# A mixture-of-experts FFN: up-projections in column quarters, gelus over two banks, down-projections by token halves, unrolled chunks

## The edit

An up becomes four matmuls of 32 columns of the weights, into the four partition quarters of its bank, with the same 512 tokens. The four PSUM banks become two tiles of two banks, and one gelu reads both banks (1024 elements). A group's downs are done in two halves of 256 tokens; TensorE's order is now two ups, half the downs of the group before last, two ups, the other half of the last group's. The ring of gelu outputs grows from 8 to 16 tiles. The 17 routing operations and 4 output additions are called one by one after chosen gate operations, instead of in clumps. Parts of the next chunks' projections move across chunk boundaries, and all engines' loops over the chunks are written out.

```diff
-        act_out = env.sb("act_out", [P, 8, CH])
+        act_out = env.sb("act_out", [P, 16, CH])
-        ps_u = [env.psum(f"u{i}") for i in range(4)]
+        ps_u = [env.psum(f"u{i}", 2) for i in range(2)]
...
-        OUT_STEPS = (16, 16, 16, 16, 20, 21, 22, 23)
+        OUT_STEPS = (22, 22, 23, 23, 26, 26, 29, 29)
+        ROUTE_STEPS = (5, 6, 8, 9, *range(10, 21), 21, 22)
+        ROUTE_FIRST = (9, 10, 12, 12, 13, 13, 14, 14, 15, 16, 16, 17, 18, 19, 20, 21, 22)
...
             def gelu(c, i):
-                act.wait_ge(u_ps.sem, u_ps.at(HIDDEN * c + i + 1))
-                act.wait_ge(e_ps.sem, e_ps.at(GROUPS * c + i // 4 - 1))
-                nc.scalar.activation(act_out[:, i % 8, :], ps_u[i % 4][:], ACT.Gelu,
+
+                act.wait_ge(u_ps.sem, u_ps.at(HIDDEN // 2 * c + i // 2 + 1))
+                act.wait_ge(e_ps.sem, e_ps.at(GROUPS * c + i // 4 - 3))
+                nc.scalar.activation(act_out[:, i % 16:i % 16 + 2, :], ps_u[i // 2 % 2][:], ACT.Gelu,
                                      scale=1.0 / (H_SCALE * W_SCALE)).then_inc(gelu_done.sem, 1)
...
-                pe.wait_ge(gelu_done.sem, gelu_done.at(HIDDEN * c + i - 3))
-                pe.matmul(ps_u[i % 4][:], w1[:, e, :], hx[:, h, :], start=True, stop=True).then_inc(u_ps.sem, 1)
-
-            def down(c, n):
+                if i % 2 == 0:
+                    pe.wait_ge(gelu_done.sem, gelu_done.at(HIDDEN // 2 * c + i // 2 - 1))
+                for j in range(4):
+                    rows = slice(HD * j, HD * (j + 1))
+                    ins = pe.matmul(ps_u[i // 2 % 2][rows, i % 2, :], w1[:, e, rows], hx[:, h, :], start=True, stop=True,
+                                    skip_group_check=True)
+                if i % 2 == 1:
+                    ins.then_inc(u_ps.sem, 1)
+
+            def down(c, n, part):
 
                 g = n % G4
-                pe.wait_ge(gelu_done.sem, gelu_done.at(HIDDEN * c + 4 * n + 4))
-                pe.wait_ge(pr_ready.sem, pr_ready.at(GROUPS * c + n - 1))
+                cols = slice(CH // 2 * part, CH // 2 * (part + 1))
+                if part == 0:
+                    pe.wait_ge(gelu_done.sem, gelu_done.at(HIDDEN // 2 * c + 2 * n + 2))
+                    pe.wait_ge(pr_ready.sem, pr_ready.at(GROUPS * c + n - 1))
                 for j in range(4):
-                    ins = pe.matmul(ps_e[n % 2][HD * j:HD * (j + 1), :], w2[:, 4 * g + j, :],
-                                    act_out[:, (4 * n + j) % 8, :], start=True, stop=True, skip_group_check=True)
-                ins.then_inc(e_ps.sem, 1)
+                    ins = pe.matmul(ps_e[n % 2][HD * j:HD * (j + 1), cols], w2[:, 4 * g + j, :],
+                                    act_out[:, (4 * n + j) % 16, cols], start=True, stop=True, skip_group_check=True)
+                if part == 1:
+                    ins.then_inc(e_ps.sem, 1)
...
                 for n in range(GROUPS):
-                    for i in range(4 * n, 4 * n + 4):
+                    for part in (1, 0):
+                        i, m = 4 * n + 2 * (1 - part), n - 1 - part
                         up(c, i)
-                    if n >= 1:
-                        down(c, n - 1)
-                    elif before:
-                        down(c - 1, GROUPS - 1)
+                        up(c, i + 1)
+                        if m >= 0:
+                            down(c, m, part)
+                        elif before:
+                            down(c - 1, GROUPS + m, part)
...
-            body(0, False, True)
-            with pe.Fori(1, CHUNKS - 1) as c:
-                body(c, True, True)
-            body(CHUNKS - 1, True, False)
-            down(CHUNKS - 1, GROUPS - 1)
+            for c in range(CHUNKS):
+                body(c)
+            down(CHUNKS - 1, GROUPS - 2, 1)
+            for part in range(2):
+                down(CHUNKS - 1, GROUPS - 1, part)
```

More of the change, by code:

```diff
@@ L1385, in ffn @@
         u_ps = env.sem("u_ps")
-        gelu_done = env.sem("gelu_done", 4)
-        e_ps = env.sem("e_ps", 2)
+        gelu_done = env.sem("gelu_done", 2)
+        e_ps = env.sem("e_ps", 4)
         pr_ready = env.sem("pr_ready", 8)
@@ L1482, in body @@
                         load_h(c + 1, h - 2)
-                    if before and h in (5, 6):
-                        store_y(c - 1, h - 5)
+                    if before and h in (6, 7):
+                        store_y(c - 1, h - 6)
             sp.wait_ge(gT_stored.sem, gT_stored.at(16))
-            body(0, False, True)
-            with sp.Fori(1, CHUNKS - 1) as c:
-                body(c, True, True)
-            body(CHUNKS - 1, True, False)
+            for c in range(CHUNKS):
+                body(c, c > 0, c + 1 < CHUNKS)
             for n in range(2):
@@ L1526, in _ @@
             low_parts(0)
-            with pool.Fori(0, CHUNKS - 1) as c:
-                body(c, True)
-            body(CHUNKS - 1, False)
+            for c in range(CHUNKS):
+                body(c, c + 1 < CHUNKS)
         @block.vector
@@ L1557, in selected, with less_maximum @@
                 dve.wait_ge(top_step.sem, top_step.at(TOP * c + n))
-            def less_maximum(c):
+            def less_maximum(c, part):
                 logits = ps_f[:].rearrange("p (g e) -> p g e", e=E)
[L1562 to L1579, removed]
-                src = w_rest if n else w
[L1581 to L1596, removed]
+                if part == 0:
+                    dve.wait_ge(logits_ps.sem, logits_ps.at(c + 1))
+                    nc.vector.tensor_reduce(top[:], logits, AX, ALU.max).then_inc(top_step.sem, 1)
+                else:
+                    selected(c, 1)
+                    nc.vector.tensor_tensor(w[:], logits, wide(top[:]), ALU.subtract).then_inc(less_max.sem, 1)
@@ new lines, in softmax @@
+            def softmax(c, part):
+                if part == 0:
+                    dve.wait_ge(exp_done.sem, exp_done.at(c + 1))
+                    nc.vector.tensor_reduce(den[:], w[:], AX, ALU.add).then_inc(top_step.sem, 1)
+                    selected(c, 2)
+                    nc.vector.reciprocal(den[:], den[:]).then_inc(top_step.sem, 1)
+                else:
+                    selected(c, 3)
+                    nc.vector.tensor_tensor(w[:], w[:], wide(den[:]), ALU.mult).then_inc(top_step.sem, 1)
@@ new lines, in choose @@
+            def choose(c, n, part):
+                at = 4 + 6 * n + part
+                src = w_rest if n else w
+                selected(c, at)
+                if part == 0:
+                    nc.vector.tensor_reduce(top[:], src[:], AX, ALU.max).then_inc(top_step.sem, 1)
+                elif part == 1:
+                    nc.vector.tensor_tensor(eq[:], src[:], wide(top[:]), ALU.is_equal).then_inc(top_step.sem, 1)
+                elif part == 2:
+                    nc.vector.tensor_tensor(eq[:], eq[:], rk[:].unsqueeze(1).broadcast_to([P, G, E]), ALU.mult
+                                            ).then_inc(top_step.sem, 1)
+                elif part == 3:
+                    nc.vector.tensor_reduce(top[:], eq[:], AX, ALU.max).then_inc(top_step.sem, 1)
+                elif part == 4:
+                    nc.vector.tensor_tensor(hot[:, n], eq[:], wide(top[:]), ALU.is_equal).then_inc(top_step.sem, 1)
+                else:
@@ L1601, in choose, with make_gates, route @@
                                                    ).then_inc(top_step.sem, 1)
[L1602 to L1610, removed]
+            def make_gates(c, part):
+                selected(c, TOP - 2 + part)
+                if part == 0:
+                    nc.vector.tensor_tensor(eq[:], hot[:, 0], hot[:, 1], ALU.add).then_inc(top_step.sem, 1)
+                else:
+                    dve.wait_ge(gT_ps.sem, gT_ps.at(c))
+                    nc.vector.tensor_tensor(gates[:].rearrange("p t (h e) -> p (t h) e", e=E), eq[:], w[:], ALU.mult
+                                            ).then_inc(top_step.sem, 1)
+            def route(c, s):
+                if s < 2:
+                    less_maximum(c, s)
+                elif s < 4:
+                    softmax(c, s - 2)
+                elif s < 15:
+                    choose(c, (s - 4) // 6, (s - 4) % 6)
+                else:
+                    make_gates(c, s - 15)
             def gate(c, n):
@@ L1626, in evacuate_comb @@
                 nc.vector.tensor_copy(comb[:, q, :], ps_y[:]).then_inc(comb_ready.sem, 1)
[L1628 to L1636, removed]
@@ L1638, in body, with finish @@
-            def body(c, before, more, ahead):
+            def finish(c, n, part):
+                if part == 0:
+                    dve.wait_ge(y_ps.sem, y_ps.at(2 * c + n + 1))
+                    dve.wait_ge(y_stored[n].sem, y_stored[n].at(16 * c))
+                    nc.vector.tensor_tensor(y[:, n, :, :], ps_y[:].rearrange("p (t d) -> p t d", t=2), bob[:], ALU.add
+                                            ).then_inc(y_part.sem, 1)
+                else:
```

(115 more changed lines are left out.)

## What the kernel has to compute

```python
h = x @ Wm + bm
t = h.reshape(bs * L_ * H, HD)                    # 32768 rows of 32
w = jax.nn.softmax(t @ expert_emb, axis=-1)       # 16 experts
topw, topi = jax.lax.top_k(w, 2)
hmid = gelu(einsum('td,edi->tei', t, W1) + b1)    # 128 hidden per expert
eo = einsum('tei,eio->teo', hmid, W2) + b2
sel = take_along_axis(eo, topi[:, :, None], axis=1)
comb = (sel * topw[:, :, None]).sum(axis=1)
out = comb.reshape(bs, L_, d) @ Wo + bo           # then x = x + out
```

## Where the time went without the edit

| | before |
|---|---|
| Median of 3 runs | 1803.4 us (1797.13 to 1812.99) |
| The profiled execution, its own time | 1798.17 us |
| Its span | 1796.4 us |
| PE busy over the span | 1607.0 us (89%) |
| ACT / DVE / POOL busy | 1238.1 / 1215.8 / 415.2 us |
| 1280 to 1375 us (FFN): PE / ACT / DVE / POOL busy | 89.00 / 82.64 / 52.09 / 35.58 of 95 us |
| the same stretch: granted TensorE clock, DMA share | 1.00, 0.55 |
| ScalarE's table load for exp, once a chunk | at 1334.55 us, and four chunks later at 1668.0 us |

### Profiler output for the unedited kernel

How to read it: one execution, slowest core, us unless ns; L and a number is a source line. 1 busy time by engine, 2 the same in 40 slices (tenths; PEclk the granted TensorE clock), 3 DMA queues, 4 the chain that set the end, 5 groups by cost and what they waited for, 6 DMA issues and landing times. The chain is left out here.

```text
span 1796.4 us, 39096 instructions
## 1 busy us (share of the span) xinstructions
PE 1607.0 (89%) x11360; PEld 810.4 (45%) x11360; DVE 1215.8 (68%) x2553; ACT 1238.1 (69%) x2551; POOL 415.2 (23%) x329
## 2 busy tenths in 40 slices
PE   4899999847999999999999983889999999999997
PEld 2566666523565656566665652223232323233222
DVE  6777777745888888888888875273646556473733
ACT  2566666644666666666666643799898988889895
POOL 3333323200000000000000001234334334334343
PEclk8999999978999999999999995999999999999999
DMA  7111111112233333222223313555555555645563
GB/s 226 55 41 37 39 39 38 36 48 59 59 64 77 64 73 73 58 58 58 58 58 69 77 30 72 125 125 124 131 121 133 123 123 122 136 113 133 125 146 71
DMA packets 141961, 153.57 MB, mean 85 GB/s; under 512 B 23331, under 2 KB 90547, under 8 KB 141878
## 3 DMA queue, kind: packets, MB, share of 16 engines
q1 hardware_dynamic: 136086, 146.16, 35.9%
q10 hardware_dynamic: 5792, 6.49, 1.2%
HBM read 87.42 MB, written 10.50 MB: 55 GB/s over the span
## 5 line engine op out<-in xcount | busy, mean ns | idle before, releaser
L1742 ACT ACTIVATE p_act_out<-p_ps_u 128x512 f32<-128x512 f32 x1024 | 519.5, 612 | 69.1 <-PE p_ps_u L1833 63.6
L1620 DVE SCALAR_TENSOR_TENSOR p_pr<-p_ps_e,p_b2c,p_gb 128x512 f32<-128x512 f32 x256 | 189.7, 749 | 312.4 <-PE p_ps_e L1841 239.0
L1833 PE MATMUL p_ps_u<-p_hx,p_w 99*128 99x512 f16 x1024 | 279.1, 385 | 20.3 <-ACT p_act_out L1742 10.2
L1841 PE MATMUL p_ps_e<-p_act_out,p_w 128*32 128x512 f32 x2048 | 274.9, 609 | 14.2 <-DVE p_pr L1620 13.6
L1109 ACT ACTIVATE p_prob<-p_ps_s,p_nmax 128x512 f32<-128x512 f32 x256 | 175.3, 685 | 156.3 <-DVE p_nmax L968 155.5
L1511 POOL TENSOR_TENSOR p_half<-p_pr 128x1024 f32<-128x1024 f32 x64 | 151.2, 2363 | 371.3 <-DVE p_pr L1620 367.2
L965 DVE TENSOR_REDUCE p_smax<-p_ps_s 128x1 f32<-128x512 f32 x256 | 175.9, 687 | 46.2 <-PE p_ps_s L1213 46.2
L363 DVE TENSOR_REDUCE p_nm<-p_ps_s 128x4 bf16<-128x1024 f32 x128 | 157.4, 1230 | 61.7 <-PE p_ps_s L655 61.3
L1833 PEld LDWEIGHTS p_ps_u<-p_hx,p_w 99*128 99x128 f16 x1024 | 91.2, 98 | 239.1 <-ACT p_act_out L1742 163.9
L1056 POOL TENSOR_TENSOR p_kvl<-p_kvT,p_kvh 128x512 f16<-128x512 f32 x32 | 39.5, 1234 | 624.6 <-ACT p_kvh L1088 624.6
L1225 PE MATMUL p_ps_t<-ident,p_prob 128*128 128x128 f32 x1024 | 155.2, 274 | 21.7 <-DVE p_prob L977 19.3
(11 more groups left out here) (187 smaller groups left out, 2607.5 us busy)
## 6 DMA issues: line engine op xcount, KB each, us to landing
p_gb<-gates_t SPq DMA_DIRECT2D x256, 256.0 KB, 5.6
p_ks<-p_kp SPq DMA_DIRECT2D x128, 256.0 KB, 3.6
p_qs<-p_qp SPq DMA_DIRECT2D x128, 64.0 KB, 2.9
p_qs<-p_parts SPq DMA_DIRECT2D x192, 32.0 KB, 2.0
p_hx<-h_parts SPq DMA_DIRECT2D x192, 32.0 KB, 1.9
p_ks<-p_parts SPq DMA_DIRECT2D x186, 32.0 KB, 2.0
C<-in_ctx_dram ACTq DMA_DIRECT2D x4, 1024.0 KB, 11.6
out_dram<-p_y SPq DMA_DIRECT2D x16, 256.0 KB, 2.2
```

The lines of the kernel that those rows point to most:

```text
L1620: nc.vector.scalar_tensor_tensor(pr[:, h % 2, g, :], ps_e[n % 2][:], b2c[:, g:g + 1], gb[:, h % 2, g, :], ALU.add, ALU.mult).then_inc(pr_r ...
L1742: nc.scalar.activation(act_out[:, i % 8, :], ps_u[i % 4][:], ACT.Gelu, scale=1.0 / (H_SCALE * W_SCALE)).then_inc(gelu_done.sem, 1)
L1833: pe.matmul(ps_u[i % 4][:], w1[:, e, :], hx[:, h, :], start=True, stop=True).then_inc(u_ps.sem, 1)
L1841: ins = pe.matmul(ps_e[n % 2][HD * j:HD * (j + 1), :], w2[:, 4 * g + j, :], act_out[:, (4 * n + j) % 8, :], start=True, stop=True, skip_gr ...
```

## Expected

TensorE's order, almost balanced with ScalarE, was taken to bound the FFN: 55 + 14 = 69 us a chunk, taken as 74 against 83.4. Eight chunks save 75 us, rounded down to about 60: 1,745 us (1,705 to 1,815).

## Measured

The edit cost 0.87% of the run time.

The changed kernel takes 1820.7 us (median; 1818.5 to 1825.6) against 1806.9 us of the kernel before, measured again beside it: 1.0087 times the time, 95% interval [1.0054, 1.012]. It is 14 us slower, where 60 us less was forecast.

The account below looks back on a forecast made before the run.

Parts of the forecast that it names:

- the spreading of the routing: FFN chunk: routing operations spread singly were to save part of the waits, some 6 us a chunk.
- A group falls from 1.97 to 1.8 us: FFN group of four ups and four downs: 1.71 us on TensorE at full rate, 1.8 us on ScalarE, from 1.97 us.
- Gelus over two banks: ScalarE in the FFN: a gelu over 1024 elements should take about 0.9 us in a row.
- the change of shape: TensorE in the FFN: quartered ups match the downs' shape, so its cost should go; ups and downs 0.85 us each.
- Quarters might issue too slowly: FFN ups: at 100 ns a quarter, 51 us a chunk instead of 31, ending near 1,850 us; slower by over 1%: 0.16.
- Code written out might starve an engine: FFN loops: unrolled code, some eight times the loop's, could starve TensorE of instructions; no size or separate chance given.
- I take 74 us: One FFN chunk: 74 us instead of 83.4, as two buffers of two banks don't let TensorE and ScalarE overlap fully.
- TensorE (69 us): TensorE's work in one FFN chunk: 55 us of ups and downs + 14 us of other work = 69 us.
- ScalarE (67 us): ScalarE's work in one FFN chunk: 58 us of gelus at 1.8 us a group, and about 9 us of other operations.
- the 6 us of waits in the old chunk: FFN chunk before the change: 32 x 1.98 + 14 = 77 us of work, and some 6 us of waits.

## Looking back

### Why the prediction was wrong

**The main cause.** The change makes each group of the FFN faster, as forecast, and loses more than that because VectorE then reaches the gates of head 5 (the routing weights for groups 20 to 23) before they have landed. Their transfers are issued in program order behind nine reloads of the next chunk's inputs, and the reloads first wait for the store of those inputs to land. Before, VectorE needed 14.2 us from group 16 to group 20, and the gates had landed by 1346.5 us, ahead of their use at 1352.2 us; after, it needs 7.3 us, comes to them at about 1346.8 us, and they land at 1355.1 us. TensorE stands 4 to 6.5 us for it in six chunks (5.5 us on average). Issuing the store one head earlier, with nothing else changed, brought the time from 1820.7 to 1776.2 us; issuing head 5's gates ahead of the reloads brought it to 1784.2 us.

**Why the old kernel didn't wait there.** Of the 6.9 us by which VectorE comes sooner, the faster groups make 0.5 to 0.9 us (four groups at 0.13 us; 8.4 against 7.5 us in the last chunk, which has no routing for a next one). The rest is other work at these groups: eleven routing and output operations of VectorE, of which four are left after the change, and the table loads and output pieces, which were moved. With each up as one matmul of 128 columns again, groups take 2.2 us, longer than in the kernel before, and VectorE still waits 3 to 5 us for head 5's gates. So the spreading of the routing, which the prediction counted as saving waits, helped to expose this one. No run put the old order of the routing back alone.

**What the wait costs, per chunk.** From the pauses at ScalarE's table loads, a chunk takes 86.4 us in the changed kernel ((1667.85 - 1235.81)/5) and 79.5 us with the store moved ((1630.27 - 1232.80)/5); before the change it took 83.4. Of the 6.9 us between the first two, about 5.5 are TensorE's standing; the clock it comes back with adds to that. After the pause that ended at 1270.28 us the granted clock was 0.53: eight downs, an output piece, two ups and half the downs took 4.4 us (1270.28 to 1274.72) where the same sequence at clock 1.00 takes 2.5 us (1347.03 to 1349.51).

**A group falls from 1.97 to 1.8 us: right.** It measured 1.84 us where ScalarE sets the pace and 1.74 us where TensorE doesn't wait for it. Gelus over two banks follow after 0.92 us (0.9 forecast). Ups in quarters take away the change of shape: with full-width ups, and all else as in the changed kernel, half a group takes 1.11 us instead of 0.87, and the kernel 1861 us. The Trainium skill, "TensorEngine Tiling (Array Packing)", section Key Properties, says that a change of tiling mode drains TensorE; the two half groups agree, with 0.12 us for each of two changes ((1.11 - 0.87)/2). That the drain is what costs it was not tried apart from the rest.

**Quarters might issue too slowly: did not happen.** Eight quarters take 0.43 us from start to start of what follows, 54 ns each, not 100. (For 100 ns the prediction gave 1,850 us; by its own figures, 51 + 27 + 14 = 92 us a chunk, it would have been near 1,875.)

**Code written out might starve an engine: not seen in the changed kernel, and the loops cost more.** With the loops put back the kernel took 1846 us, 1.2% more than the changed kernel by their ratios to the kernel before (1.0205 against 1.0087). The Trainium skill, "Runtime: NRT & Kernel Launch", section Instruction fetch mechanics, says that running on into the next block of code is mostly hidden, while a taken branch out of the window makes the engine wait for a fetch. The trace agrees in direction: in the changed kernel TensorE's matmuls had no wait without a releaser; with loops they waited 1.1 to 1.4 us and 2.5 to 2.9 us, without a releaser, near the turn of three chunks. The amount of code loaded doesn't tell the two apart (124 packets in both). And written-out code is not wholly free of such waits: with head 5's gates issued ahead of the reloads, TensorE stood 3.14 us once in the middle of a pair of ups, where the program waits for nothing. No run shows that these waits are code fetches.

**"I take 74 us" a chunk: the step that failed.** It was taken from what TensorE (69 us) and ScalarE (67 us) have to do, and the 6 us of waits in the old chunk were treated as something that could only shrink. Neither the transfers' order nor their due times were looked at, though each head's 1 MB of gates had to be issued and had to land within the time of a head's four groups, which from group 16 on went from 14.2 to 7.3 us. Even without that wait the chunk takes 79.5 us, so the sum was short by 5.5 us as well: it allowed 5 us over TensorE's 69 for imperfect overlap, and 10.5 us were needed. In a chunk of 79.0 us with the store moved, ScalarE is busy 68.8 us, close to the 67 forecast, and its gelus wait 9.4 us for ups. An output piece of two matmul pairs, 1.06 us on TensorE, leaves ScalarE idle 0.97 us: with two buffers, almost nothing of TensorE's other work is hidden. And the two table loads with exp between them (1.28 + 0.63 + 1.28 us) leave TensorE 3.23 us without work once a chunk, where the longest such wait before was 2.4 us. With the store moved the granted clock over five chunks was 0.97, where the kernel before had 1.00, so part of the 5.5 us is slower work; how much was not separated.

### What to carry to other kernels

When a stage gets faster, list every transfer that its buffers trigger and ask when each is issued and when it is due at the new pace: one in-order queue that waits on a store puts everything behind it late, and work that you are about to move away may have hidden this. A gap whose releaser is "issue" is not evidence of code loading; look for a transfer that lands at its end. Pricing the engines' work alone gives a floor, and with buffers only one step deep the other work of the bound engine adds to it almost in full.

### What the runs showed of the hardware that was not expected

- A pause of TensorE costs more than itself: after 5.93 us of standing the stretch of 5 us had a granted clock of 0.52, and eight downs took 1.08 us instead of 0.62. After the shorter pauses of 3.23 us the next eight ups took 0.62 us in some chunks and 1.04 us in others.
- One routing operation of VectorE, the comparison that marks the chosen expert, went from 2228 to 726 ns on average. In the kernel before, one ran from 1347.78 to 1350.23 us while GpSimd's additions ran from 1347.32 to 1351.37; in the changed kernel most took 0.68 us. Standing alone is not enough: there a multiplication of the routing that took 0.68 us at 1343.88 took 1.64 us at 1332.80, while GpSimd worked from 1331.13 to 1333.90. That GpSimd is the reason wasn't tried.
- The same wait is labelled "issue" in the written-out code (8.84 us), with its transfer in the looped one (9.65 us), and with TensorE's downs in the run with full-width ups (4.83 us).
